# Scaling of the rotated keys moved from VectorE to GpSimd, with a new order of all steps

## What was changed

The multiplication of the two k tiles of a layer by their inverse norms becomes a step of its own, k_norm, in GpSimd's list. The transpose of a k tile waits for it, and the next image's inverse norms of the same layer wait until it has read the present ones. The planner's lengths are 0.7 us for each sum and 1.2 us for k_norm. PERIOD_US and all of the table WHEN are new, for steps of every engine, also those far from the local attention; of the table only the entries of rot_sum, turn and k_norm are shown.

```diff
@@ -98,12 +98,14 @@
                 op("qkv_copy", *vj, on="act", us=0.48, after=[("qkv", *vj), ("lo", *before, 3)], closes=[("QKV", *vj)])
         op("clamp", *v, on="dve", us=0.5, after=[("norms", *v, j) for j in range(4)])
         op("rnorm", *v, on="act", us=0.49, after=[("clamp", *v)])
-        op("rnorm_step", *v, on="dve", us=0.58, after=[("rnorm", *v), ("ls_max", *before, FH - 1)])
+        op("rnorm_step", *v, on="dve", us=0.58, after=[("rnorm", *v), ("ls_max", *before, FH - 1), ("k_norm", *before, 2), ("k_norm", *before, 3)])
         for j in range(4):
             vj = b, l, j
-            op("rot_sum", *vj, on="dve", us=0.6 if j < 2 else 1.33,
-               after=[("rot_sin", *vj), ("rot_cos", *vj)] + ([("rnorm_step", *v)] if j > 1 else []), closes=[("ROT2", *vj)])
-            op("turn", *vj, on="pe", us=0.5, lag=0.2, after=[("rot_sum", *vj), ("ls", *before, 3)], opens=[("bank", "TURN", *vj)], closes=[("ROT1", *vj)])
+            op("rot_sum", *vj, on="dve", us=0.7, after=[("rot_sin", *vj), ("rot_cos", *vj)], closes=[("ROT2", *vj)])
+            if j > 1:
+                op("k_norm", *vj, on="pool", us=1.2, after=[("rot_sum", *vj), ("rnorm_step", *v)])
+            op("turn", *vj, on="pe", us=0.5, lag=0.2, after=[("k_norm" if j > 1 else "rot_sum", *vj), ("ls", *before, 3)],
+               opens=[("bank", "TURN", *vj)], closes=[("ROT1", *vj)])
             op("turn_copy", *vj, on="act", us=0.49, after=[("turn", *vj), ("ls", *before, 3)], closes=[("TURN", *vj)])
         for p in range(FH // 2):
             op("ls", *v, p, on="pe", us=0.66, lag=0.2, after=[("turn_copy", *v, j) for j in range(4)] + [("rnorm_step", *v)] + ([("ls", *v, p - 1)] if p else []),
@@ -304,119 +306,120 @@
 SLOT_COUNTS = {"bank": BANKS, "nf": 2, "hf": 2, "qsq": 2, "qs": 3, "rot2": 3, "rot1": 4, "sm": 3, "pr": 3, "pt": 3, "of": 2,
                "gel": 1, "gat": 1, "ptp": 3}
 NQ = 1
-PERIOD_US = 115.2741
+PERIOD_US = 93.7833
 
...
-    "rot_sum": {(0, 0): 419.21, (0, 1): 424.23, (0, 2): 424.3, (0, 3): 424.47, (1, 0): 484.67, (1, 1): 488.98,
-        (1, 2): 492.88, (1, 3): 494.84},
...
-    "turn": {(0, 0): 417.31, (0, 1): 424.25, (0, 2): 428.89, (0, 3): 428.43, (1, 0): 490.73, (1, 1): 492.54,
-        (1, 2): 493.57, (1, 3): 494.44},
...
+    "rot_sum": {(0, 0): 341.26, (0, 1): 346.69, (0, 2): 346.94, (0, 3): 350.36, (1, 0): 402.26, (1, 1): 408.92,
+        (1, 2): 406.74, (1, 3): 409.09},
...
+    "turn": {(0, 0): 344.06, (0, 1): 347.83, (0, 2): 351.41, (0, 3): 351.99, (1, 0): 403.92, (1, 1): 405.52,
+        (1, 2): 408.05, (1, 3): 408.84},
...
+    "k_norm": {(0, 2): 351.17, (0, 3): 352.53, (1, 2): 404.82, (1, 3): 408.19},
...
@@ -439,7 +442,7 @@
     _s = signal_of(*_n)
     _seen[_s] = _seen.get(_s, 0) + 1
     COUNT[_n] = _seen[_s]
-    if _n[0] in ("qk_split", "ls_norm", "shift", "rot_sin"):
+    if _n[0] in ("qk_split", "ls_norm", "shift", "rot_sin", "k_norm"):
         POOL_BEFORE[_n] = _last
         _last = _n
     if _n[0] == "rot_sum" and _n[3] > 1:
@@ -762,7 +765,15 @@
                                              sn[:, :, hf * z:hf * z + hf].broadcast_to([P, FH, hf]), ALU.mult)
                 ins.then_inc(end("rot_sin", b, l, j), 1)
 
-            run(pool, {"qk_split": qk_split, "ls_norm": ls_norm, "shift": shift, "rot_sin": rot_sin})
+            def k_norm(b, l, j):
+                settle("k_norm", b, l, j)
+                pool.wait_ge(*done("rot_sum", b, l, j))
+                pool.wait_ge(*done("rnorm_step", b, l))
+                r1 = rot1[:, slot("ROT1", b, l, j)]
+                pool.tensor_tensor(r1, r1, rnn[:, l, j, :].unsqueeze(2).broadcast_to([P, FH, FD]), ALU.mult)\
+                    .then_inc(end("k_norm", b, l, j), 1)
+
+            run(pool, {"k_norm": k_norm, "qk_split": qk_split, "ls_norm": ls_norm, "shift": shift, "rot_sin": rot_sin})
 
         @block.scalar
         def _(act):
@@ -1130,6 +1141,9 @@
             def rnorm_step(b, l):
                 i = 2 * turn_of("rnorm_step", b, l)
                 dve.wait_ge(*done("rnorm", b, l))
+                if b >= 1:
+                    for j in (2, 3):
+                        dve.wait_ge(*done("k_norm", b - 1, l, j))
                 dve.tensor_tensor(r2[:, l], rn[:, l], rn[:, l], ALU.mult).then_inc(newton_step, 1)
                 dve.wait_ge(newton_step, i + 1)
                 dve.tensor_tensor(r2[:, l], r2[:, l], ssc[:, l], ALU.mult).then_inc(newton_step, 1)
@@ -1149,14 +1163,7 @@
                 r1, r2_ = rot1[:, slot("ROT1", b, l, j)], rot2[:, slot("ROT2", b, l, j)]
                 dve.wait_ge(*done("rot_cos", b, l, j))
                 dve.wait_ge(*done("rot_sin", b, l, j))
-                if j < 2:
-                    dve.tensor_tensor(r1, r1, r2_, ALU.add).then_inc(end("rot_sum", b, l, j), 1)
-                    return
-                dve.tensor_tensor(r1, r1, r2_, ALU.add).then_inc(rsm_step, 1)
-                dve.wait_ge(rsm_step, RSM[b, l, j])
-                dve.wait_ge(*done("rnorm_step", b, l))
-                dve.tensor_tensor(r1, r1, rnn[:, l, j, :].unsqueeze(2).broadcast_to([P, FH, FD]), ALU.mult)\
-                    .then_inc(end("rot_sum", b, l, j), 1)
+                dve.tensor_tensor(r1, r1, r2_, ALU.add).then_inc(end("rot_sum", b, l, j), 1)
 
             def ls_max(b, l, h):
                 s, src = slot("SM", b, l, h), bank("LS", b, l, h)
@@ -1388,7 +1395,7 @@
                           start=True, stop=True).then_inc(end("qkv", b, l, j), 1)
 
             def turn(b, l, j):
-                pe.wait_ge(*done("rot_sum", b, l, j))
+                pe.wait_ge(*(done("rot_sum", b, l, j) if j < 2 else done("k_norm", b, l, j)))
                 for sm, n in freed("TURN", b, l, j):
                     pe.wait_ge(sm, n)
                 for k in range(INNER // P):
```

More of the change, by code:

```diff
@@ L306 @@
 NQ = 1
-PERIOD_US = 115.2741
+PERIOD_US = 93.7833
 WHEN = {
     "x_load": {(): 0.0},
[L312 to L378, removed]
-    "rot_sum": {(0, 0): 419.21, (0, 1): 424.23, (0, 2): 424.3, (0, 3): 424.47, (1, 0): 484.67, (1, 1): 488.98,
-        (1, 2): 492.88, (1, 3): 494.84},
-    "turn": {(0, 0): 417.31, (0, 1): 424.25, (0, 2): 428.89, (0, 3): 428.43, (1, 0): 490.73, (1, 1): 492.54,
-        (1, 2): 493.57, (1, 3): 494.44},
[L383 to L396, removed]
[5 rows of a table removed]
-    "lt_copy": {(0, 0): 433.42, (0, 1): 438.04, (0, 2): 446.31, (0, 3): 443.85, (0, 4): 448.85, (0, 5): 448.91,
[4 rows of a table removed]
-    "lo_copy": {(0, 0): 444.81, (0, 1): 447.45, (0, 2): 454.19, (0, 3): 454.23, (1, 0): 511.84, (1, 1): 525.61,
-        (1, 2): 524.95, (1, 3): 527.92},
-    "wo": {(0,): 456.69, (1,): 522.25},
-    "wo_y": {(0,): 453.23, (1,): 529.69},
-    "ga": {(0,): 465.45, (1,): 538.9},
-    "ga_gelu": {(0,): 471.27, (1,): 542.41},
-    "ga_gate": {(0, 0): 461.75, (0, 1): 465.34, (0, 2): 474.65, (1, 0): 542.06, (1, 1): 542.97, (1, 2): 543.15},
-    "w2": {(0,): 472.4, (1,): 547.46},
-    "w2_y": {(0,): 479.29, (1,): 547.87},
-    "fin": {(): 562.89},
-    "out": {(): 569.22},
-    "out_copy": {(): 567.83},
-    "store": {(): 568.85},
@@ new lines @@
+    "stats": {(): 141.44},
+    "rstd": {(): 143.0},
+    "norm": {(): 158.46},
+    "xnt": {(): 159.69},
+    "h": {(): 161.22},
+    "xb": {(): 178.56},
+    "logit": {(): 191.18},
+    "hot": {(): 188.52},
+    "oht": {(): 194.83},
+    "oht_copy": {(): 196.59},
+    "oht_rows": {(): 205.54},
+    "qk": {(0,): 178.3, (1,): 181.77},
+    "qk_copy": {(0,): 179.9, (1,): 185.95},
+    "qk_split": {(0,): 183.09, (1,): 199.01},
+    "scatter": {(0,): 181.81, (1,): 200.53},
+    "sing": {(): 236.48},
@@ new lines @@
+    "sing_mask": {(): 236.49},
+    "v": {(): 227.24},
+    "v_copy": {(): 237.18},
+    "gather": {(0,): 209.07, (1,): 219.16},
+    "seg_rows": {(0,): 205.58, (1,): 210.71},
+    "s": {(0,): 217.17, (1,): 221.94, (2,): 222.54, (3,): 228.24, (4,): 235.73, (5,): 238.48, (6,): 239.05,
+        (7,): 242.81, (8,): 252.88, (9,): 257.64, (10,): 260.51, (11,): 263.09, (12,): 267.42, (13,): 268.83,
+        (14,): 272.54, (15,): 273.26},
+    "s_max": {(0,): 223.29, (1,): 224.34, (2,): 229.74, (3,): 233.19, (4,): 235.67, (5,): 239.88, (6,): 239.95,
+        (7,): 241.05, (8,): 258.13, (9,): 259.15, (10,): 263.11, (11,): 265.26, (12,): 267.76, (13,): 269.13,
+        (14,): 273.17, (15,): 273.7},
@@ new lines @@
+    "mparts": {(0,): 246.48, (1,): 274.97},
+    "mturn": {(0,): 247.32, (1,): 280.47},
+    "mturn_copy": {(0,): 248.5, (1,): 276.68},
+    "mload": {(0,): 250.67, (1,): 279.49},
+    "st": {(0,): 265.3, (1,): 272.92, (2,): 277.31, (3,): 279.43, (4,): 281.97, (5,): 284.83, (6,): 286.06,
+        (7,): 286.51, (8,): 288.84, (9,): 290.84, (10,): 293.23, (11,): 296.51, (12,): 298.44, (13,): 302.51,
+        (14,): 308.54, (15,): 309.92},
+    "st_exp": {(0,): 265.12, (1,): 273.76, (2,): 276.94, (3,): 278.81, (4,): 281.9, (5,): 282.91, (6,): 285.32,
+        (7,): 287.57, (8,): 289.07, (9,): 292.5, (10,): 297.54, (11,): 301.06, (12,): 304.32, (13,): 305.01,
```

(64 more changed lines are left out.)

## What the kernel has to compute

```python
def _layer(x, ...):                       # x: 32 x 256 x 128, twice per image
    qkv = shift_token(x) @ wqkv           # 128 -> 3 * 512
    q, k, v = split(qkv)                  # 8 heads of 64
    q = l2norm(q) * qs                    # l2norm(t) = t / max(norm(t), 1e-12)
    k = l2norm(k) * ksc
    q, k = rotary_xpos(q, k)              # t * cos * scale + rotate_half(t) * sin * scale
    o = local_attention(q, k, v)          # windows of 64, each sees itself and the one before
    x = x + o @ wo
    h = layernorm(shift_token(x)) * lg + lb
    a, g = split(h @ w1 + b1)
    return x + (a * gelu(g)) @ w2 + b2
```

## Where the time went without the edit

| | before |
|---|---|
| time, median of 3 runs | 3232.63 us (3232.3 to 3239.82) |
| profiled execution, its own time | 3240.58 us |
| its span | 3238.5 us |
| TensorE matmul (PE) busy | 2633.5 us (81%) |
| VectorE (DVE) busy | 2300.1 us (71%) |
| ScalarE (ACT) busy | 2257.9 us (70%) |
| GpSimd (POOL) busy | 1230.1 us (38%) |
| granted TensorE clock, mean | 0.947 of full speed |
| chain that ended last, by engine | PE 37%, DVE 23%, ACT 20%, issue 15%, POOL 3% |

### Profiler output for the unedited kernel

The page is one execution under the profiler, slowest core; times in us unless marked ns, Lnnn a source line. Parts: engine busy times, 40 slices in busy tenths (PEclk is TensorE's granted clock), DMA queues, the critical chain, the costliest instruction groups (busy, mean ns, idle before and its releaser), DMA issues.

```text
span 3238.5 us, 62953 instructions
## 1 busy us (share of the span) xinstructions
PE 2633.5 (81%) x19213; PEld 1537.7 (47%) x19213; DVE 2300.1 (71%) x6133; ACT 2257.9 (70%) x5571; POOL 1230.1 (38%) x2060
## 2 busy tenths in 40 slices
PE   2688888888888888888888888888888888888876
PEld 2344455444454444445444545544445444545443
DVE  3667778766778877777877667877777876777753
ACT  0477776767777777777777777677777677777673
POOL 1243434343434343443434343334343434333331
PEclk7799999999999999999999999999999999999997
DMA  2111100111100111100011100011110011110000
GB/s 99 34 34 36 32 26 20 31 36 36 33 24 20 31 36 36 35 26 26 22 36 36 35 28 24 21 36 35 36 30 26 18 35 36 36 32 24 16 3 2
DMA packets 97417, 98.30 MB, mean 30 GB/s; under 512 B 7428, under 2 KB 83652, under 8 KB 96964
## 3 DMA queue, kind: packets, MB, share of 16 engines
q1 hardware_dynamic: 97092, 94.29, 9.4%
HBM read 59.62 MB, written 29.36 MB: 27 GB/s over the span
## 4 chain that ended last, share of the span: by engine, by line
PE 37%; DVE 23%; ACT 20%; issue 15%; POOL 3%; DMA 1%; SPq 1%; DVEq 0%; ACTq 0%; POOLq 0%
PE banks L1420 4%; DVE negm L1050 4%; PE banks L1436 4%; ACT PT L823 3%; DVE ss L1123 3%; PE banks L1459 3%; PE banks L1447 3%; PE banks L1410 3%; PE banks L1299 2%; PE banks L1412 2%; PE banks L1332 2%; PE banks L1319 2%; PE banks L1387 2%; PE banks L1470 2%; DVE rot L1144 2%
## 5 line engine op out<-in xcount | busy, mean ns | idle before, releaser
L729 POOL TENSOR_SCALAR Pr<-Pr,rsum 128x128 f32<-128x128 f32 (+1 forms) x1024 | 393.3, 399 | 1072.1 <-DVE rsum L1175 1070.3
L1050 DVE TENSOR_REDUCE negm<-banks 128x4 f32<-128x1024 f32 x512 | 619.8, 1217 | 55.3 <-PE banks L1299 49.1
L823 ACT ACTIVATE PT<-banks 128x1024 f32<-128x1024 f32 x512 | 513.6, 1028 | 130.0 <-PE banks L1319 128.4
L761 POOL TENSOR_TENSOR rot<-qs,rope 128x256 f32<-128x256 f32 x512 | 492.6, 996 | 94.5 <-ACT qs L854 91.8
L1387 PE MATMUL banks<-fqkv,sh 128*128 128x512 f32 x768 | 376.9, 614 | 6.4 <-POOL sh L750 6.3
L879 ACT ACTIVATE Pr<-Sm,nmx 128x128 f32<-128x128 f32 x512 | 203.7, 398 | 245.2 <-DVE nmx L1169 239.0
L748 POOL COPY sh<-yT 64x256 f32<-64x256 f32 x128 | 63.4, 495 | 720.0 <-DVE yT L1196 391.3
L1420 PE MATMUL banks<-con,Pr 128*128 128x128 f32 x1536 | 274.9, 288 | 41.5 <-POOL Pr L729 29.3
L1332 PE MATMUL banks<-PT,vaug 128*32 128x256 f32 x4096 | 278.6, 390 | 17.6 <-ACT PT L823 17.4
L1299 PE MATMUL banks<-KA,QA 56*128 56x256 bf16 x2048 | 215.1, 291 | 91.4 <-DMA KA<-scratch 29.2
L887 ACT ACTIVATE PTs<-banks 128x384 f32<-128x384 f32 x512 | 241.2, 485 | 41.7 <-PE banks L1420 40.3
(11 more groups left out here) (181 smaller groups left out, 5363.7 us busy)
## 6 DMA issues: line engine op xcount, KB each, us to landing
scratch<-parts SPq DMA_DIRECT2D x64, 384.0 KB, 2.8
QA<-scratch SPq DMA_DIRECT2D x128, 96.0 KB
KA<-scratch SPq DMA_DIRECT2D x128, 96.0 KB
QA<-scratch SPq DMA_DIRECT2D x128, 64.0 KB
KA<-scratch SPq DMA_DIRECT2D x128, 64.0 KB
xt<-x_dram SPq DMA_DIRECT2D x32, 128.0 KB, 2.8
QA<-scratch SPq DMA_DIRECT2D x128, 32.0 KB
KA<-scratch SPq DMA_DIRECT2D x128, 32.0 KB
```

What stands on the lines that cost most here:

```text
L729: ins = pool.tensor_scalar(v, v, rsum[:, s, t:t + 1], 1.0, ALU.mult, ALU.mult)
L761: ins = pool.tensor_tensor(r[:, :, hf * z:hf * z + hf], q[:, :, hf * (1 - z):hf * (1 - z) + hf], sn[:, :, hf * z:hf * z + hf].broadcast_to ...
L823: act.activation(PT[:, slot("P", b, p)], pair("ST", b, p), ACT.Exp).then_inc(end("st_exp", b, p), 1)
L1050: dve.tensor_reduce(negm[:, :, :, p], pair("S", b, p), AX.X, ALU.max, negate=True).then_inc(end("s_max", b, p), 1)
```

## On the chip

The edit cost 1.1% of the run time.

The changed kernel took 3273.32 us (median of 4 runs, 3267.2 to 3275.04), beside 3236.23 us for the kernel before; the ratio is 1.011 with a 95% interval of 1.0088 to 1.0133. The profiled execution took 3267.2 us, with a span of 3265.1 us.

A forecast was written before the change was run, and what follows sets the result against it. It took a mix of TensorE's own work and the handovers to it as the bound. Some 20 us off VectorE's list and another 20 from shorter waits and the new order, less a few for the handover, gave 3195 us; range 3110 to 3265.

The forecast's parts named there:

- The step that 88.5 us come off VectorE, and some 20 of them off the end: VectorE's list: 128 multiplications of 0.692 us leave; VectorE holds 23% of the chain that ended last, so some 20 us gained.
- The step that the new order, fitted to the new lengths, and shorter waits for VectorE give another 20 us: TensorE's waits for VectorE (hF, rot, negm) shrink a little and the order fits the new lengths: together another 20 us.
- The step that GpSimd needs 1.2 to 1.9 us each and the handover grows by at least 0.5 us, which gives back a few us: GpSimd's 128 new operations: 150 to 245 us in all; each k handover at least 0.5 us longer, costing a few us.
- The rival, that the transposes of k wait behind GpSimd's in-order list: TensorE's k transposes: 64 layers delayed 1 us cost 64 us less the 20 gained, about 3280 us; slower overall: 0.25.

## Afterwards

### Why the prediction was wrong

The prediction was 3195 us, faster by 41 us; measured was 3273 us, slower by 37.

**The main cause.** In the changed kernel TensorE runs out of work in layer 0 between the last transpose of q and the scores: in one image it idles 4.00 us there, where it idled 1.94 before, and the granted clock then falls from 2.4 to 1.2 GHz. Between 500 and 2700 us it fell at this place in all 23 images, where it had done so in 10; the time at the low clock behind it went from 41.0 to 177.4 us, and everywhere else it stayed the same. The loss hangs on it: with four constant matmuls per image put into this one hole, which release nothing and add 115 us of TensorE work, the low clock was gone there (0.0 us) and the kernel took 3213.6 us in place of 3273.3. The kernel before, treated in the same way in its smaller holes, gained only some 21 us, to 3210.3 us at a mean clock of 0.965; the changed kernel with three of its holes filled took 3206.7 us at 0.968. So at about the same clock the 37 us are gone. The Trainium skill, page "TensorE: Matmul & The Clock Gate", section "HAM oscillation — how this bites in real kernels", describes a loop in which TensorE waits in each turn, its clock falls, and the next turn starts at the low clock. The granted clock of 1.00 before and 0.50 after the hole, in each image, agrees; there each turn has one wait for a DMA, and here it was several waits for other engines, of at most 2.00 us each.

**Where the hole comes from.** From the new order, and not from the handover to GpSimd. In the 8 us in front of the first scores of layer 0 TensorE idled 2.03 us on the mean in the kernel before, 1.93 with the old order and the scaling on GpSimd, 4.91 with the new order and the scaling left on VectorE, and 4.06 in the changed kernel. The timeline of the changed kernel names three waits. The first scaling waits for the inverse norms, which stand behind two of the sums in VectorE's new list and stood ahead of them in the old one: they are ready 0.43 us after TensorE ran out of work, where they were ready over 2 us ahead of it before the change (a gap of 2.00 us in place of 1.09). Scores of the other attention now stand in TensorE's list between the two transposes of k and wait for VectorE's row maxima (1.03 us). The first scores of layer 0 wait for the copy of the last transpose, or for a VectorE product that ends at nearly the same time (1.05 us). In time, the order alone cost 87 us (3322.7 us with the scaling left on VectorE), the move alone 53 (3288.8 us with the old order), and in the new order the move gives 49 back. The 82 us by which the span grew with the order alone are TensorE busy time (2633.5 to 2715.5 us), at an unchanged idle time (605.0 and 604.6 us).

**The step that 88.5 us come off VectorE, and some 20 of them off the end.** The operations did go, but VectorE's busy time fell by 16.0 us only. With the old order it fell by 84.0 us (to 2216.1), so the rest came back through the new order, in operations that lasted longer, among them the sums of the rotation from 207.2 to 220.9 us in all, one cast of the row maxima from 12.2 to 37.7, one product of the inverse norms from 12.3 to 26.4 (the last two also with the new order and the scaling on VectorE, 37.1 and 26.9). In the new order the sums take 170.3 us with the scaling on VectorE and 220.9 with it on GpSimd: the moved work took 50.6 of its 88.5 us back there. The trace shows how: a sum begun 0.49 us after the scaling on GpSimd lasted 1.42 us in place of 0.68, and ended 0.55 us after it. The Trainium skill, page "SBUF — State Buffer", section "Who interferes with whom", says that a VectorE instruction with two SBUF inputs contends with a GpSimd instruction that reads SBUF, and that the order of issue decides which of the two is blocked; those two durations agree. And of the 20 us at the end nothing came: with the old order, where VectorE got its 84.0 us, the kernel was 53 us slower.

**The step that the new order, fitted to the new lengths, and shorter waits for VectorE give another 20 us.** This is the step that failed most. The wait for hF did shrink, from 62.1 to 9.2 us, and TensorE's idle time in all by 46.3 us. But its busy time grew by 72.9 us with the same matmuls, as many of those behind the hole ran at half clock (on the mean, with gat 587 ns in place of 492, the transposes of rot 336 in place of 291). The sum had no term for the clock: it took a microsecond of waiting as worth a microsecond wherever it stands. Nor was the gain of 41 us there underneath: at about the same clock the changed kernel was only some 4 us ahead of the kernel before (3206.7 and 3210.3 us), and their intervals overlap.

**The step that GpSimd needs 1.2 to 1.9 us each and the handover grows by at least 0.5 us, which gives back a few us.** The sizes were right, 1.20 us against 0.69. The price of a few us was not: with the old order this alone cost 53 us (by its interval, 32 to 68), and what makes up this cost is not shown.

**The rival, that the transposes of k wait behind GpSimd's in-order list, with a time of about 3280 us.** Its time was near, its mechanism was not what happened. GpSimd was not busy with other steps when k was due: it was idle before each of the 128 scalings, 148.1 us in all, 108.0 of them waiting for the inverse norms and 40.1 for the sums. That the time came out near is luck.

The measured time lies outside the range of 3110 to 3265 us, and slower had been given a chance of 0.25.

What stays open: the three waits are read from the timeline, and which of the shifted steps makes most of the hole was not tried; nor is it shown whether the changed kernel, filled, is really faster than the kernel before, filled. Their ratios to the kernel before, 0.9899 and 0.9947, have intervals that overlap and were taken on different chips.

### What to carry to other kernels

Where TensorE is about 80% busy, read a planned order for its gaps by place as well as in sum: add the idle time of each thin stretch, and look at the granted clock of the stretch behind it, since a total of waits that shrinks (by 46 us here) can go with matmul time that grows by more (73 us). Moving work to an idle engine need not take it off the first engine in full when both work on the same memory at the same time (of 88.5 us, 84.0 came off in one order and 16.0 in the other); compare the busy time of the neighbours, too. A cheap test for the clock is to put constant matmuls into the gap, in front of the wait and no longer than the idle time of the whole stretch (3.60 us in a stretch with 4.0 us idle here), after checking which step really comes first in the list.

### What was not expected of the hardware

- Adding 115 us of TensorE work made the kernel 60 us faster; adding 242 us made it 67 us faster.
- The clock fell though no gap of TensorE in front of the scores of layer 0 was longer than 2.00 us: with gaps of 2.00, 1.03 and 1.05 us and 0.7 and 1.0 us of work between them in the image shown, and much the same in the others, it fell to 0.50 in 23 of 23 images. In the kernel before, with nearly the same gaps in every image (1.09 and 0.57 us the largest), it fell at this place in 10 of 23.
- A 128x512 matmul in f32 takes 0.90 us (3.60 us for four) and stands as two records in the trace, whose times overlap: one record is 592 ns on the mean.
- The scaling on GpSimd took 1.04 or 1.05 us in 64 cases and 1.36 us in the other 64; in the timeline, the 1.36 us stand beside a rotation product and a sum on VectorE, and the 1.04 us beside its row maxima.
